# Experts in three passes: the first sequence's 256 places, the other 384, and seven tiles by a table

## The chip, the cores and the metric

One core of a Trainium2 chip runs the whole program. The metric is the time of one execution on the device in microseconds (us). The kernel before takes 456.01 us, the median of three runs (455.99 to 456.18). All cycles and idle times below come from one profiled execution of it.

## The reference: what is computed

A small language-model tower of one block, over 2 sequences of 1024 tokens with 128 features (2048 tokens, 16 tiles of 128). Token embeddings with a gate, then two layers of a selective scan with 16 states per feature, then a layer with 8 experts of which each token takes two. Only the last part changes:

```
logits = xf @ Wr + br;  probs = softmax(logits)        # xf: the normalised rows, 2048 x 128
topk_p, topk_i = top_k(probs, 2)
cap = ceil(1.25 * 2048 * 2 / 8)                         # 640 places in each expert
pos  = how many of the earlier (token, choice) pairs went to the same expert
keep = pos < cap                                        # later ones are dropped
expert_in[e, pos] = xf[token]                           # for the kept ones
h = gelu(expert_in @ W1[e] + b1[e])                     # 128 -> 512
expert_out = h @ W2[e] + b2[e]                          # 512 -> 128
y[token] = sum over its kept choices of expert_out * normalised weight
```

The output is the sum of the embeddings, the scan layers' result and `y`.

## The kernel before, in words

Each engine has its own instruction stream, written out by hand, and semaphores tie the streams together. An engine works through its stream in order, so an instruction that waits holds up everything behind it on that engine. SyncE's and GpSimd's streams issue DMAs in the same way.

**Front.** GpSimd gathers the embeddings, masks half of them (L450), fills a zero tile (L452), makes the selection matrix by three selects over 3968 columns (L454, helper L439) and some constants, of which `iota_e` (L457) is the last. SyncE writes the zero tile over the two buffers in DRAM that the expert layer scatters into: `x_rows` (L369, 5120 rows of 130 words) and `y_tok` (L370, two results of 128 words per token). Meanwhile VectorE combines the embedding's experts (`combine`, L795) and computes moments; between them stands `shift` (L808), a tiny operation on 4 columns, which ScalarE's normalising (L540) waits for. The normalised rows are transposed and go into the first projections.

**Scan.** Four phases: two layers times two sequences. In each, 16 states pass through VectorE's scan (L973) and GpSimd's products (L465 and L473), with rows that SyncE broadcasts from DRAM into a ring of 16 slots of the tile `big` (L386).

**Router.** It runs in three turns (`ROUTED`, L72): the first sequence's 8 tiles while the last phase ends, and the second sequence's in two turns of 4 tiles after it. `router(r)` on VectorE finds the two best experts per token and counts per partition (L905). TensorE's `positions(r)` turns the counts into positions by two matmuls (L1218). VectorE computes the place of each (token, choice) pair, `expert * 640 + position` (L921 to L926), or a place out of bounds for dropped ones. GpSimd then scatters the normalised rows, one indirect DMA for each tile and choice, 32 in all (L492). Each row carries its token number and its first choice in two more columns.

**Experts.** When all 32 have landed (`scattered`, L402), SyncE loads the first experts' rows, 640 of them as 5 tiles; a partition holds 5 consecutive rows. TensorE transposes the 5 tiles (L1276), VectorE copies them out of PSUM (L1008, L1012), TensorE computes the hidden layer in 4 chunks of 128 features (`hidden`, two matmuls of 320 columns a chunk, L1286), ScalarE applies bias and GELU (L690), TensorE computes 5 tiles of the output in two parts of 2 and 3 tiles (`outputs`, L1296), VectorE adds the bias (L1030), and GpSimd scatters the rows into `y_tok` (L504), to the token's first or second result, as `destinations` (L1018 to L1024) tells; empty places have a destination out of bounds. Weights and rows have two buffers each, and SyncE loads the next ones as these come free (L405 to L412). The loops over experts run in the engines. TensorE's order is in `expert` (L1300): the next expert's transposes and first hidden chunk come ahead of the current outputs. All matmuls of a program line `mm` show as L1060.

**End.** When all scatters into `y_tok` have landed, SyncE and ScalarE load both results of each token (`load_choice`, L318), and VectorE, with ScalarE and GpSimd for the last group, adds them with their weights (L1047, L698, L510), and SyncE stores the output.

A float32 matmul shows as two records in the trace, a transpose as one.

Of the kernel before, what the change touches and what calls it, by code (L numbers as in the profile page):

```python
# [18 lines left out]
ALU = mybir.AluOpType  # L19
# [22 lines left out]
def tower_kernel(nc, ids, emb_gate, tok_w, tok_b, A_log, W_B, b_B, W_C, b_C, W_dt, b_dt,  # L42
# [14 lines left out]
    ROWS = NE * CAP  # L57
    ST = CAP // P
# [15 lines left out]
    assert ROWS % P == 0 and CAP % P == 0 and NSPLIT * NS == 32  # L74
# [8 lines left out]
    with ctx:  # L83
# [62 lines left out]
        def bank(i, n=1):  # L146
# [7 lines left out]
        zero = big[:, 4:14, :].rearrange("p a b -> p (a b)")[:, 0:ROWS * (D + 2) // P]  # L154
# [3 lines left out]
        o0 = 3 * L  # L158
        w1b = [flat[:, o0 + i * FF:o0 + (i + 1) * FF] for i in range(2)]
        w2b = [flat[:, o0 + (2 + i) * FF:o0 + (3 + i) * FF].rearrange("p (c d) -> p c d", d=D) for i in range(2)]  # L160
        o1, XW = o0 + 4 * FF, ST * (D + 2)
        xb = [flat[:, o1 + i * XW:o1 + (i + 1) * XW].rearrange("p (t c) -> p t c", c=D + 2) for i in range(2)]
        o2 = o1 + 2 * XW
        xeT = [flat[:, o2 + i * CAP:o2 + (i + 1) * CAP] for i in range(2)]
        ob = [flat[:, o2 + (2 + i) * CAP:o2 + (3 + i) * CAP].rearrange("p (t d) -> p t d", d=D) for i in range(2)]
        o3 = o2 + 4 * CAP
        hid = [flat[:, o3 + i * FC * CAP:o3 + (i + 1) * FC * CAP].rearrange("p (f c) -> p f c", f=FC) for i in range(2)]
# [18 lines left out]
        is_second = sb("is_second", [P, ST])  # L186
        dest = sb("dest", [P, ST])
        dest_i = [sb(f"dest_i{i}", [P, ST], U32) for i in range(2)]

# [7 lines left out]
         z2T_ready, z2T_copied, logits_ready, shifted, exped, counted, pos_ready, idx_made, scattered,  # L197
# [9 lines left out]
            z2T_ready z2T_copied logits_ready shifted exped counted pos_ready idx_made scattered  # L207
# [5 lines left out]
        w_in = [sem(f"w_in{i}") for i in range(2)]  # L213
        rows_in = [sem(f"rows_in{i}") for i in range(2)]
        rows_out, outputs_free = sem("rows_out"), sem("outputs_free")
# [80 lines left out]
        HID_RING, OUT_RING = 2, 2  # L296
# [18 lines left out]
        PARTS = ((0, ST // 2), (ST // 2, ST))  # L315
# [9 lines left out]
        def part_psum(a):  # L325
            return bank(6 + a)[:, 0:(PARTS[a][1] - PARTS[a][0]) * D].rearrange("p (t d) -> p t d", d=D)

# [17 lines left out]
        def _(sp):  # L345
# [23 lines left out]
            sp.dma_start(x_rows.rearrange("(p n) d -> p (n d)", p=P), zero).then_inc(zeroed, 16)  # L369
            sp.dma_start(y_tok.rearrange("(p n) d -> p (n d)", p=P), zero[:, 0:TOPK * T * D // P]).then_inc(zeroed, 16)  # L370
# [19 lines left out]
            rows_v = x_rows.rearrange("(e p t) c -> p e t c", p=P, e=NE)  # L390

            def load_weights(e, i):
                sp.dma_start(w1b[i], W1[:, e, :]).then_inc(w_in[i], 16)
                sp.dma_start(w2b[i].rearrange("p c d -> p (c d)"), W2[:, e, :]).then_inc(w_in[i], 16)

            def load_rows(e, i):
                sp.dma_start(xb[i], rows_v[:, e, :, :]).then_inc(rows_in[i], 16)

            sp.wait_ge(g_ready, H_RING + NS * NPH)
            for i in range(2):  # L400
                load_weights(i, i)
            sp.wait_ge(scattered, 16 * TOPK * NT)  # L402
            for i in range(2):
                load_rows(i, i)
# [951 lines left out]
```

## Time and profile before

| | us |
|---|---|
| median of three runs | 456.01 |
| the profiled execution, device time | 455.49 |
| its span in the trace | 453.7 |
| TensorE busy (share of the span) | 313.9 (69%) |
| VectorE busy | 314.7 (69%) |
| GpSimd busy | 319.5 (70%) |
| ScalarE busy | 185.3 (41%) |
| first expert's first transposes | 346.71 |
| last expert matmul ends | 430.10 |
| loads of `y_tok` issued | 436.11 |

The device time holds 1.8 us that lie around the span. A busy share is a mean over stages that have different limits, so it is read by stretch. The row of the granted TensorE clock gives it in tenths of full speed for 40 slices of 11.34 us each; in tables by stretch 1.00 is the full 2.4 GHz and 0.50 is 1.2 GHz. In the chain of waits each piece is what the end of the program was waiting for at that time. In timelines a bracket gives the engine's idle time before the instruction and what ended it.

### The profile page before, as it was taken

How to read it: one execution, taken by the hardware profiler on the slowest of the kernel's cores; microseconds unless marked ns; L12 is line 12 of the kernel's file. 1: busy time of each engine (PE TensorE's matmuls, PEld its weight loads, DVE VectorE, ACT ScalarE, POOL GpSimd, SP SyncE). 2: the span in 40 equal slices, each digit the busy share in tenths (PEclk: the TensorE clock that was granted, in tenths of full speed). 3: DMA queues.
4: the chain of work that ended last, by engine and by line, in shares of the span. 5: the costliest groups of instructions: out<-in, count | busy, mean ns of one | idle time of the engine just before them, and what ended most of it. 6: DMA issues, size and time to landing. Idle time of an engine off the chain costs nothing.

```text
span 453.7 us, 4060 instructions
## 1 busy us (share of the span) xinstructions
PE 313.9 (69%) x1120; PEld 171.7 (38%) x1120; DVE 314.7 (69%) x568; ACT 185.3 (41%) x240; POOL 319.5 (70%) x212
## 2 busy tenths in 40 slices
PE   0199553788779785997779875966103999999800
PEld 0155321333234332342223333525102777888600
DVE  6568849999999999999999999746800223222116
ACT  1014585337638474583637731262100333332202
POOL 6759804999999996999979996547671155544522
PEclk9999985699889998899988989996555999999955
DMA  4511838986997089941998100211112144342043
GB/s 92 110 19 59 363 70 293 361 289 165 297 382 203 12 213 325 346 135 24 287 382 290 48 0 0 60 58 53 36 34 69 34 123 134 96 134 68 17 135 147
DMA packets 37369, 67.65 MB, mean 149 GB/s; under 512 B 7660, under 2 KB 8245, under 8 KB 37095
## 3 DMA queue, kind: packets, MB, share of 16 engines
q1 hardware_dynamic: 33958, 61.82, 43.2%
q0 software_dynamic: 2816, 4.57, 3.5%
q10 hardware_dynamic: 576, 1.05, 0.7%
q8 instruction: 7, 0.11, 0.1%
q14 instruction: 12, 0.09, 0.1%
HBM read 57.59 MB, written 11.08 MB: 151 GB/s over the span
## 4 chain that ended last, share of the span: by engine, by line
PE 35%; DVE 25%; issue 15%; ACT 11%; DMA 7%; POOL 5%; SPq 2%; ACTq 0%; DVEq 0%; POOLq 0%; PEldq 0%
PE ps L1060 33%; DVE h_ring L973 9%; DVE ps L960 5%; ACT a_ring L654 3%; POOL x_rows L492 2%; DMA big<-in_W 2%; POOL g_ring L473 2%; DMA a_ring<-y_tok 2%; SPq L358 1%; DVE tok L795 1%; DVE h_ring L1047 1%; DVE du L946 1%; DVE ps L944 1%; ACT dt L602 1%; ACT work L615 1%
## 5 line engine op out<-in xcount | busy, mean ns | idle before, releaser
L473 POOL TENSOR_TENSOR g_ring<-h_ring,big 128x1024 f32<-128x1024 f32 x64 | 149.0, 2350 | 12.4 <-DVE h_ring L973 9.0
L1060 PE MATMUL ps<-g_ring,ident 128*128 128x512 f32 x256 | 130.8, 645 | 0.0
L973 DVE TENSOR_TENSOR_SCAN h_ring<-a_ring,ps 128x1024 f32<-128x1024 f32 x40 | 90.8, 2280 | 0.8
L1060 PE MATMUL ps<-big 128*128 128x128 f32 (+1 forms) x448 | 76.1, 328 | 3.2 <-ACT big L690 1.0
L504 POOL DMA_INDIRECT y_tok<-big,dest_i x40 | 38.9, 971 | 53.7 <-DVE big L1030 39.4
L1060 PEld LDWEIGHTS ps<-g_ring,ident 128*128 128x128 f32 x256 | 53.3, 209 | 56.4 <-issue 49.5
L465 POOL TENSOR_TENSOR a_ring<-du,big 128x1024 f32<-128x1024 f32 x24 | 56.4, 2352 | 19.9 <-DVE du L946 15.1
L1060 PEld LDWEIGHTS ps<-big 128*128 128x128 f32 x448 | 60.1, 194 | 16.6 <-issue 5.8
L1060 PE MATMUL ps<-split,sel 96*128 96x512 bf16 x112 | 37.7, 398 | 41.4 <-DVE h_ring L973 38.7
L690 ACT ACTIVATE big<-ps,b_sb 128x640 f32<-128x640 f32 x32 | 25.4, 794 | 74.4 <-PE ps L1060 74.4
L973 DVE TENSOR_TENSOR_SCAN h_ring<-ps,a_ring 128x1024 f32<-128x1024 f32 x24 | 54.5, 2270 | 1.3 <-ACT ps L651 1.3
L651 ACT ACTIVATE ps<-dt,negA 128x1024 f32<-128x1024 f32 x24 | 26.8, 1118 | 55.5 <-DVE h_ring L973 55.4
L960 DVE TENSOR_TENSOR ps<-du,ps 128x1024 f32<-128x1024 f32 x40 | 48.0, 1214 | 1.7 <-PE ps L1060 1.6
L492 POOL DMA_INDIRECT x_rows<-big,into x32 | 31.3, 977 | 19.5 <-DVE into L926 10.3
L654 ACT ACTIVATE a_ring<-dt,negA 128x1024 f32<-128x1024 f32 x40 | 44.5, 1137 | 0.2
L1030 DVE TENSOR_TENSOR big<-ps,b_bc 128x256 f32<-128x256 f32 (+1 forms) x16 | 7.9, 491 | 44.3 <-PE ps L1060 44.3
L1060 PEld LDWEIGHTS ps<-split,sel 96*128 96x128 bf16 x112 | 8.9, 101 | 76.7 <-DVE h_ring L973 54.0
L1060 PE MATMUL ps<-tokw,big 128*128 128x512 f32 (+1 forms) x64 | 24.1, 486 | 0.0
L434 POOL DMA_INDIRECT big<-in_emb_gate,idx x16 | 15.4, 965 | 6.7 <-issue 4.3
L1276 PE MATMUL ps<-ident,big 128*128 128x128 f32 x40 | 6.3, 292 | 19.8 <-DMA big<-x_rows 19.8
L1012 DVE COPY big<-ps 128x640 f32<-128x640 f32 x7 | 5.8, 825 | 19.3 <-PE ps L1276 19.3
L795 DVE SCALAR_TENSOR_TENSOR tok<-ps,oh,tok 128x128 f32<-128x128 f32 x64 | 17.1, 339 | 2.1 <-ACT tok L554 2.1
(161 smaller groups left out, 343.3 us busy)
## 6 DMA issues: line engine op xcount, KB each, us to landing
big<-bc_dram SPq DMA_DIRECT2D x88, 512.0 KB, 11.6
big<-in_W SPq DMA_DIRECT2D x16, 256.0 KB
x_rows<-big SPq DMA_DIRECT2D x1, 2600.0 KB, 9.8
big<-x_rows SPq DMA_DIRECT2D x8, 325.0 KB, 3.0
y_tok<-big SPq DMA_DIRECT2D x1, 2048.0 KB, 14.0
a_ring<-y_tok SPq DMA_DIRECT2D x4, 256.0 KB, 5.3
a_ring<-y_tok ACTq DMA_DIRECT2D x4, 256.0 KB, 6.3
out<-h_ring SPq DMA_DIRECT2D x4, 256.0 KB, 2.4
```

The source lines that it names most:

```text
L434: v.indirect_dma_start(emb[:, j, :], None, emb_gate, bass.IndirectOffsetOnAxis(ap=idx[:, j:j + 1], axis=0)).then_inc(emb_in[h], 16)
L465: v.tensor_tensor(a_ring[:, u % GU, :], du[:, u // NS % 2, :], row_slot(u, 0), ALU.mult)\
L473: v.tensor_tensor(g_ring[:, u % GU, :], h_ring[:, u % GU, :], row_slot(u, 1), ALU.mult)\
L492: v.indirect_dma_start(x_rows, bass.IndirectOffsetOnAxis(ap=into[:, k, j:j + 1], axis=0), z2[:, j, :], None, bounds_check=ROWS - 1, oob_is ...
L504: v.indirect_dma_start(y_tok, bass.IndirectOffsetOnAxis(ap=dest_i[e % 2][:, t:t + 1], axis=0), ob[e % 2][:, t, :], None, bounds_check=TOPK ...
L651: v.activation(bank(2 * (n % 2), 2), step, ACT.Exp, scale=scale).then_inc(a_ready, 1)
L654: v.activation(a_ring[:, n % GU, :], step, ACT.Exp, scale=scale).then_inc(a_ready, 1)
L690: v.activation(hid[i][:, f, :].rearrange("p (a b) -> p a b", a=2), bank(2 * (f % 2), 2).rearrange("p (a b) -> p a b", a=2)[:, :, 0:CAP // ...
L795: ins = v.scalar_tensor_tensor(tok[:, j, :], y, oh[:, j, e:e + 1], tok[:, j, :], ALU.mult, ALU.add)
L960: v.tensor_tensor(bank(2 * (n % 2), 2), du[:, p % 2, :], bank(2 * (n % 2), 2), ALU.mult)\
L973: v.tensor_tensor_scan(h_ring[:, n % GU, :], decay, added, 0.0, ALU.mult, ALU.add)\
L1060: return v.matmul(out_ap, lhsT, rhs, start=start, stop=stop)
```

## The change

Each expert's places are now 640 + 256 = 896 in `x_rows` (`SPAN`): 256 for the first sequence, and after them those of the second. An expert's rows of the first sequence start at its base; the second sequence's base lies later by `room` = max(0, 256 - count of the first sequence), so that its rows always start at place 256 or later. Work comes in 23 units: 8 of two tiles (each expert's first 256 places), 8 of three tiles (places 256 to 639), and `N_OVER` = 7 of one tile, for rows that lie beyond place 640. Which expert and which rows such a tile takes is computed on VectorE as a table of two integers per tile (`over_table`); SyncE reads them into registers and loads that tile's rows, weights and biases from there. 7 is the most that 2048 later pairs can need.

The loads of the first pass wait for the first sequence's 16 scatters alone (`scattered[0]`), those of the second for the other 16 (`scattered[1]`). All 8 experts' weights stay in the tile `big` and are loaded as its slots come free in the last phase of the scan; the third pass loads its weights over those of the first seven experts, each after that expert's second unit. The copies of the transposed rows move from VectorE to ScalarE. There are 8 output buffers and 3 row buffers. The engine loops are written out. The zero tile is a third of `x_rows` (7296 rows now) and is written three times.

```diff
-    ROWS = NE * CAP
-    ST = CAP // P
+    FIRST = 2 * P
+    SPAN = CAP + FIRST
+    SPARE = NE * SPAN
+    ROWS = SPARE + P
+    LATE = 2 * T // NSEQ
+    N_OVER = max(a + 2 * b for b in range(NE + 1) for a in range(NE + 1 - b)
+                 if a * (CAP - FIRST + 1) + b * (CAP - FIRST + P + 1) <= LATE)
+    UNITS = ([(e, 0, FIRST // P) for e in range(NE)] + [(e, FIRST, (CAP - FIRST) // P) for e in range(NE)]
+             + [(None, t, 1) for t in range(N_OVER)])
+    OB_RING, XB_RING = 8, 3
+    OVER = 2 * NE
...
         def load_choice(engine, k):
-            engine.wait_ge(rows_out, 16 * ST * NE)
+            for q in range(len(UNITS) - OB_RING, len(UNITS)):
+                engine.wait_ge(rows_out[q % OB_RING], 16 * tiles_in_slot(q))
...
+        def rows_bank(q, n):
+            return bank(6 + q % 2)[:, 0:n * P]
+        def out_bank(q, n):
+            return bank(4 + q % 2)[:, 0:n * D].rearrange("p (t d) -> p t d", d=D)
...
-            sp.dma_start(x_rows.rearrange("(p n) d -> p (n d)", p=P), zero).then_inc(zeroed, 16)
-            sp.dma_start(y_tok.rearrange("(p n) d -> p (n d)", p=P), zero[:, 0:TOPK * T * D // P]).then_inc(zeroed, 16)
+            for n, rows in ((3, x_rows), (2, y_tok)):
+                v_ = rows.rearrange("(p n w) d -> p n (w d)", p=P, n=n)
+                width = v_.shape[2]
+                sp.dma_start(v_, zero[:, None, 0:width].broadcast_to([P, n, width])).then_inc(zeroed, 16)
...
+            for e in range(NE):
+                wait_row_used(sp, ROWS_USED[3 + e - NS])
+                sp.dma_start(wts[e][:, 0:FF], W1[:, e, :]).then_inc(w_in[e], 16)
+                sp.dma_start(wts[e][:, FF:2 * FF], W2[:, e, :]).then_inc(w_in[e], 16)
+            def load_rows(q):
+                e, s0, n = UNITS[q]
+                if q == 0:
+                    sp.wait_ge(scattered[0], 16 * TOPK * TPS)
+                if q == NE:
+                    sp.wait_ge(scattered[1], 16 * TOPK * TPS)
+                if q == OVER:
+                    sp.wait_ge(table_ready, 1)
+                if q >= XB_RING:
+                    sp.wait_ge(xeT_ready, q - XB_RING + 1)
+                    sp.wait_ge(dest_ready, q - XB_RING + 1)
+                if q >= OVER:
+                    r0 = sp.value_load(over_i[0:1, 1, s0:s0 + 1], min_val=0, max_val=SPARE)
+                    rows = x_rows[bass.ds(r0, P), :]
+                else:
+                    rows = x_rows[e * SPAN + s0:e * SPAN + s0 + n * P, :]
+                sp.dma_start(xb[q % XB_RING][:, 0:n, :], rows.rearrange("(p t) c -> p t c", p=P))\
+                    .then_inc(rows_in[q % XB_RING], 16)
+            def load_over(t):
+                if t == 0:
+                    sp.wait_ge(table_ready, 1)
+                e = sp.value_load(over_i[0:1, 0, t:t + 1], min_val=0, max_val=NE - 1)
...
+                sp.wait_ge(out_psum, NE + t + 1)
...
+            for q in range(len(UNITS)):
+                load_rows(q)
+                if 0 <= q - 13 < N_OVER:
+                    load_over(q - 13)
@@ GpSimd @@
+            for q, (_, _, n) in enumerate(UNITS):
+                pool.wait_ge(dest_ready, q + 1)
+                pool.wait_ge(out_copied, q + 1)
+                for t in range(n):
+                    v.indirect_dma_start(y_tok, bass.IndirectOffsetOnAxis(ap=dest_i[q % OB_RING][:, t:t + 1], axis=0),
+                                         ob[q % OB_RING][:, t, :], None, bounds_check=TOPK * T - 1, oob_is_err=False)\
+                        .then_inc(rows_out[q % OB_RING], 16)
@@ ScalarE @@
+            copy_rows(0)
+            copy_rows(1)
+            gelus(0)
+            for q in range(len(UNITS)):
+                if q + 2 < len(UNITS):
+                    copy_rows(q + 2)
+                if q + 1 < len(UNITS):
+                    gelus(q + 1)
@@ VectorE, router(r) @@
+                dve.wait_ge(base_ready, min(r, 1) + 1)
+                for k in range(TOPK):
+                    own.mark(v.tensor_tensor(own_base[:, k, js, :], ohk[:, k, js, :], bc_e(base[:, min(r, 1), :]), ALU.mult))
+                own.need(own.count)
+                own.mark(v.tensor_reduce(start[:, :, js], own_base[:, :, js, :], AX.X, ALU.add))
...
+            def destinations(q):
+                e, t, n = UNITS[q]
+                wait_rows_in(dve, q)
+                if q >= OB_RING:
+                    dve.wait_ge(rows_out[q % OB_RING], 16 * tiles_in_slot(q - OB_RING))
...
+            destinations(0)
+            destinations(1)
+            for q in range(len(UNITS)):
+                output(q)
+                if q == TABLE_AT:
+                    over_table()
+                if q + 2 < len(UNITS):
+                    destinations(q + 2)
@@ TensorE, positions(r) @@
+                mm(count_bank[:, HALF - NE:HALF], ones_bf[:, :], cum[:, :, js.stop - 1])
...
+            def hidden(q):
+                n = UNITS[q][2]
+                pe.wait_ge(xeT_copied, q + 1)
+                wait_weights(pe, q)
+                for f in range(FC):
+                    if q > 0:
+                        pe.wait_ge(hid_ready, FC * (q - 1) + f + 1)
+                    mm(bank(f)[:, 0:n * P], w1_of(q)[:, f * P:(f + 1) * P], xeT[q % 2][:, 0:n * P]).then_inc(hid_psum, 1)
...
+            rows_in_(0)
+            rows_in_(1)
+            hidden(0)
+            for q in range(len(UNITS)):
+                if q + 2 < len(UNITS):
+                    rows_in_(q + 2)
+                if q + 1 < len(UNITS):
+                    hidden(q + 1)
+                outputs(q)
```

`TABLE_AT` is 3. `over_table` is 15 small VectorE operations that depend on each other: the rows of each expert beyond place 640, their tiles, a running sum of them, and by comparison with it the expert and first row of each of the 7 tiles. `load_over` also loads the two biases of the tile's expert before the weights. `wait_row_used` waits until the scan has used the row that lay in a slot.

## Rows read from the trace of the kernel before

**Rows 1.** The page: busy us by engine; granted clock in tenths by slice.
```profile
PE 313.9 (69%) x1120; PEld 171.7 (38%) x1120; DVE 314.7 (69%) x568; ACT 185.3 (41%) x240; POOL 319.5 (70%) x212
...
PEclk9999985699889998899988989996555999999955
```

**Rows 2.** Table by stretch, TensorE alone: from:to, length, busy (instructions), clock, DMA share, GB/s.
```profile
327.00:346.00 19.00, 0.00 (x0) 0.50 0.15 46
...
353.00:354.00 1.00, 1.00 (x4) 0.70 0.00 0
```

**Rows 3.** Chain of waits, 290 us to the end: start, us, what.
```profile
341.46 2.18 DMA x_rows<-big,into
343.66 3.00 DMA big<-x_rows
346.71 1.34 PE ps L1276 x5
...
375.92 5.82 PE ps L1060 x44
...
385.83 7.96 PE ps L1060 x52
```

**Rows 4.** Timeline of GpSimd, 300 to 325 us: start, us, instruction, count, idle before.
```profile
300.31 1.12 POOL L492 DMA_INDIRECT x_rows<-big,into  x1 [8.64 <-DVE into L926]
...
319.64 0.97 POOL L492 DMA_INDIRECT x_rows<-big,into  x1 [0.30 <-issue]
```

**Rows 5.** Timeline of the experts, 365 to 380 us, all engines.
```profile
369.48 0.42 DVE L1030 TENSOR_TENSOR big<-ps,b_bc 128x256 f32<-128x256 f32 x1 [3.18 <-PE ps L1060]
...
374.00 0.71 PE L1276 MATMUL ps<-ident,big 128*128 128x128 f32 x5
...
379.19 0.42 DVE L1030 TENSOR_TENSOR big<-ps,b_bc 128x256 f32<-128x256 f32 x1 [3.04 <-PE ps L1060]
```

**Rows 6.** Timeline of the end of the experts, 424 to 437 us, all engines.
```profile
425.37 4.73 PE L1060 MATMUL ps<-big 128*128 128x128 f32 x40 [0.98 <-ACT big L690]
427.46 0.43 DVE L1030 TENSOR_TENSOR big<-ps,b_bc 128x256 f32<-128x256 f32 x1 [5.21 <-PE ps L1060]
428.72 0.97 POOL L504 DMA_INDIRECT y_tok<-big,dest_i  x1 [2.84 <-DVE big L1030]
...
436.11 1.76 SPq L323 DMA_DIRECT2D a_ring<-y_tok  x4
```

**Rows 7.** Timeline of GpSimd, 38 to 55 us.
```profile
38.68 4.43 POOL L452 MEMSET big<- 128x5200 f32 x1
43.08 11.44 POOL L439 TENSOR_SCALAR_AFFINE_SELECT sel<-sel 128x3968 bf16<-128x3968 bf16 x3
```

**Rows 8.** Timeline of VectorE, the same stretch.
```profile
39.79 0.16 DVE L808 SCALAR_TENSOR_TENSOR rstd<-mv,rstd 128x4 f32<-128x4 f32 x1 [0.98 <-ACT rstd L526]
...
46.48 0.32 DVE L808 SCALAR_TENSOR_TENSOR rstd<-mv,rstd 128x4 f32<-128x4 f32 x1 [1.03 <-ACT rstd L526]
...
53.29 1.24 DVE L808 SCALAR_TENSOR_TENSOR rstd<-mv,rstd 128x4 f32<-128x4 f32 x1 [0.98 <-ACT rstd L526]
```

**Rows 9.** DMA issues by line: count, KB each, us from issue to landing.
```profile
y_tok<-big SPq DMA_DIRECT2D x1, 2048.0 KB, 14.0
```

**Rows 10.** Timeline of SyncE's DMA issues, 60 to 85 us.
```profile
63.18 22.99 SPq L386 DMA_DIRECT2D big<-bc_dram  x18
```

**Rows 11.** Timeline of the router's last turn, 326 to 328 us: TensorE, then VectorE.
```profile
326.66 0.21 PE L1060 MATMUL ps<-cum,ones_bf 128*128 128x32 bf16 x1 [4.56 <-DVE cum L905]
...
326.93 0.28 DVE L918 TENSOR_TENSOR own_pos<-ohk,ps 128x32 f32<-128x32 f32 x2
327.25 0.22 DVE L920 TENSOR_REDUCE posk<-own_pos 128x8 f32<-128x64 f32 x1
```

**Rows 12.** ScalarE: two copies of 128 columns (timeline); GELUs of 640 by shape (groups).
```profile
28.87 0.62 ACT L554 ACTIVATE tok<-ps,oh 128x128 f32<-128x128 f32 x2 [5.89 <-PE ps L1060]
...
L690 ACT ACTIVATE big<-ps,b_sb 128x640 f32<-128x640 f32 x32 | 25.4, 794 | 74.4 <-PE ps L1060 74.4
```

More of the change, by code:

```diff
@@ L73, in tower_kernel @@
     N_LOADS = 14
[L74 removed]
+    assert ROWS % P == 0 and CAP % P == 0 and FIRST == 2 * P and NSPLIT * NS == 32 and N_OVER <= NE
     x_rows = nc.dram_tensor("x_rows", [ROWS, D + 2], F32, kind="Internal").ap()
@@ L185, in tower_kernel @@
         into = sb("into", [P, TOPK, NT], U32)
-        is_second = sb("is_second", [P, ST])
-        dest = sb("dest", [P, ST])
-        dest_i = [sb(f"dest_i{i}", [P, ST], U32) for i in range(2)]
+        base = sb("base", [P, NSEQ, NE])
+        own_base = sb("own_base", [P, TOPK, NT, NE])
+        start = sb("start", [P, TOPK, NT])
+        room = sb("room", [P, NE])
+        late = sb("late", [P, 4, NE])
+        passed = sb("passed", [P, 2, N_OVER, NE])
+        over = sb("over", [P, 4, N_OVER])
+        over_e = sb("over_e", [P, N_OVER])
+        over_i = sb("over_i", [P, 2, N_OVER], I32)
+        iota_t = sb("iota_t", [P, N_OVER])
+        is_second = sb("is_second", [P, WIDEST])
+        dest = sb("dest", [P, WIDEST])
+        dest_i = [sb(f"dest_i{i}", [P, WIDEST], U32) for i in range(OB_RING)]
         (ids_in, tok_in, weights_in, wbc_in, wbc_zero, idx_ready, consts_ready, zero_ready, zeroed, negA_ready,
@@ L1026, in output @@
-            def output(e, i):
-                destinations(e, i)
-                for a, (t0, t1) in enumerate(PARTS):
-                    dve.wait_ge(out_psum, 2 * e + a + 1)
-                    v.tensor_tensor(ob[i][:, t0:t1, :], part_psum(a),
-                                    b2_bc[:, bass.ds(e, 1), :].broadcast_to([P, t1 - t0, D]), ALU.add)\
-                        .then_inc(out_copied, 1)
-            with dve.Fori(0, NE // 2 - 1) as k:
-                for i in range(2):
-                    e = 2 * k
-                    rows_next(e + i + 1, 1 - i)
-                    output(e + i, i)
@@ L1300, in expert @@
-            def expert(e, i):
-                for f in range(1, FC - 1):
-                    hidden(e, i, f)
-                rows_in_(e + 1, 1 - i)
-                hidden(e, i, FC - 1)
-                hidden(e + 1, 1 - i, 0)
-                outputs(e, i)
-            rows_in_(0, 0)
-            hidden(0, 0, 0)
-            with pe.Fori(0, NE // 2 - 1) as k:
-                for i in range(2):
-                    expert(2 * k + i, i)
-            expert(NE - 2, 0)
-            for f in range(1, FC):
-                hidden(NE - 1, 1, f)
@@ new lines, in outputs @@
+            def outputs(q):
+                n = UNITS[q][2]
+                pe.wait_ge(hid_ready, FC * (q + 1))
+                if q >= 2:
+                    pe.wait_ge(out_copied, q - 1)
+                elif q == 1:
+                    pe.wait_ge(idx_made, len(ROUTED))
+                for t in range(n):
+                    for f in range(FC):
+                        last = mm(out_bank(q, n)[:, t, :], hid[q % 2][:, f, t * P:(t + 1) * P], w2_of(q)[:, f, :],
+                                  f == 0, f == FC - 1)
+                last.then_inc(out_psum, 1)
```

219 lines of the change are left out of this document (114 added, 105 removed).

## The prediction

> **What bounds the kernel now.** I read the page's summary first [rows 1]: no engine is busy for more than 70% of the span, so there are stages with different limits, and the granted clock says where to look: it stands at 5 or 6 tenths in four slices between 306 and 352 us, where TensorE had little to do. The table by stretch [rows 2] makes that exact: from 327 to 346 us TensorE does nothing at all. The chain of waits [rows 3] says why: it runs through GpSimd's scatters into `x_rows`, the landing of the last one, the load of the first expert's rows, and only then the first transposes at 346.71 us. GpSimd's own rows [rows 4] show the 32 scatters, the 16 of the first sequence from 300.31 to 320.61 us, the last of the second from 341.46 [rows 3], one per 1.276 us. After that TensorE is the bound: an expert takes 9.71 to 9.73 us (two like outputs of neighbouring experts begin at 369.48 and 379.19, [rows 5]). The end is a serial chain [rows 6]: last matmul at 430.10, VectorE's bias, three scatters, their landing, and the loads of `y_tok` at 436.11. From there to the end of the span are 17.6 us, which nothing in the change touches. The profiled execution took 455.49 us, 0.5 us under the median of 456.01; I sum against the former and add 0.5.
>
> **The front.** The zero tile shrinks from 5200 to 2470 columns (7296 x 130 / 128 / 3). Its fill took 4.43 us [rows 7], so it should take 2.1, and the three selects behind it begin 2.3 us earlier. In [rows 8] VectorE's tiny L808 takes 0.16 us while the fill runs, but 0.32 at 46.48 and 1.24 at 53.29, and both times ends where a select of 3.81 us ends (46.9 and 54.5). I read it as a wait for the running select. The selects' ends move to 44.6, 48.4 and 52.2: the second L808 then waits 1.6 us more, and the third, by then behind the last select, 1.1 less. ScalarE's normalising, and so the first projection, hangs on it: +0.5 us. If the selects don't hold the second one up, the third's 1.1 go: -1.1; if the third still waits, +1.6. The Trainium skill (SBUF — State Buffer, "SBUF: two separate sides") says that a VectorE operation with two SBUF inputs and a GpSimd operation that reads SBUF exclude each other for a whole instruction. The rows agree, the fill, which reads nothing, having held nothing up; by that rule the term is the +0.5, without it the -1.1. More is zeroed, 5.9 MB for 4.76, issued at 40.8 for 43.1: the second fill landed 14.0 us after its issue [rows 9], 14.4 after the first's, so 5.9 MB take 17.9 and land at 58.7, ahead of the row loads at 63.18 [rows 10] that wait for them. Nothing; if that cover went, each us late is a us.
>
> **The weights.** All 16 loads of 256 KB are issued as the last scans free their slots, where two a turn went before. At the rate of the zeroing 4.2 MB take 12.7 us: even if they began at the first scatter, 300.31, they would be in by 313, and the first use is at 328. Nothing is lost.
>
> **The router.** Each turn gains two products and a reduction, and a few small operations for the bases. In turn 0 VectorE waits for TensorE's counts and then for ScalarE, over 2 us each, and hides them. In turns 1 and 2 nothing does: 0.28 + 0.22 us by the like pair [rows 11], 0.5. Turn 1's delays turn 2; turn 2's own falls behind the counts that TensorE waits for. An extra matmul of 0.2 us [rows 11] stands ahead of the first transposes. Together +0.7; nothing in it can shorten the turn, so 0 below, twice that above.
>
> **TensorE's start.** The first 16 scatters land 2.18 us after the last one's start [rows 3, 4], at 321.8; the load took 3.0 us [rows 3], so unit 0's rows are in at about 325, units 1 and 2 some 0.4 behind each other. TensorE's counts end at 326.9 [rows 11]; +0.5 and +0.7 give 328.1 for the first transposes, for 346.71: 18.6 us earlier. Rows are late only if the load takes 3 us more.
>
> **TensorE's work.** Per tile of 128 rows, at full clock: transposes 0.71/5 = 0.142 [rows 5]. The 44 records in 5.82 us (4 of 320 columns, 40 of 128) and the 52 in 7.96 (12 and 40) [rows 3] give 0.267 and 0.119 us each; 16 of the former and 40 of the latter an expert are 0.854 and 0.950 a tile. Sum 1.946, times 5 the period of 9.73: no gaps now. Widths of 256 and 384 cost the same per column. Before 40 tiles, after 16 + 24 + 7 = 47: 91.5 us, 13.7 more. In the 7 single tiles the hidden layer's records are 128 wide and cost the output's 0.119 instead of 0.107: 56 x 0.012 = 0.7. The start is at half clock as it was. It rose between 353 and 354 us [rows 2], so of the dense work from 348.95 on about 4.5 us ran at half, which cost 2.25; with the four first transposes (0.55) and ScalarE's first copy (0.1) 2.9. TensorE ends at 328.1 + 91.5 + 0.7 + 2.9 = 423.2 if nothing holds it up.
>
> **What could hold it up.** ScalarE gets the copies. It needs 0.31 us for 128 columns and 0.79 for a GELU of 640 [rows 12]; between these I estimate 0.4 for a copy of 256 and 0.46 for a GELU: 2.3 us a unit against TensorE's 3.9; at 128 columns 0.31 + 4 x 0.38 = 1.8 against 2.0. VectorE's output and destinations are 0.42 [rows 5] and three operations of 0.2. The table, 15 small chained operations at the 0.22 of [rows 11], is 3.3 to 3.6 us behind the fourth unit; the rows of unit 8 are asked for after it, at about 353.5, and land at 356.5, just when TensorE wants them: 0.3. In the third pass the ring of three leaves little lead: unit 20's rows are asked for after unit 15's output, 1.0 us of VectorE, a register load, 0.4 of issue and 3.0 of flight, against two steps of 2.0: a stall of 0.4 plus the register load, once. No row shows such a load; between nothing and a row load's 3.0 [rows 3] I take 0.6, nearer a DMA's issue (0.44, [rows 6]), as it ends in a register. The Trainium skill (DMA: Bandwidth & Descriptors, "Latency and other measured facts") puts the floor of a tensor load at about 0.6 us; no row here shows it. Sum: 1.3 us; TensorE ends at 424.5. GpSimd is free of `x_rows` at 343.4; 47 scatters at 1.276 are 60 us, to 403.4, and if each of 23 units pays the 0.83 us that lie between VectorE's end and its start [rows 6], to 422.4. So it follows TensorE. Unit 8's destinations wait for unit 0's scatters: landed at 348, wanted at 360.
>
> **The end.** The last unit has one tile: 0.04 to VectorE, 0.3 there (128 columns, under the 0.43 of 256), 0.83 to GpSimd [rows 6], 2.18 to landing [rows 3], 0.2 for eight semaphores instead of one: 3.5 us behind TensorE, for 6.0 now. Loads at 428.0 for 436.11, 8.1 less: 455.49 - 8.1 = 447.4, with the 0.5 **448**.
>
> **Rivals.**
> *The single tiles run as a chain* (0.22). Transposes 0.14, copy 0.4, hidden 0.95, GELU 0.4, output 0.95 and some waits are 3.1 us if nothing overlaps, for 2.0: 7 x 1.1 = 8, so 456, no change; at half of it 452. For it: small operations, a ring of three. Against: each engine's order leaves a unit of lead, and an expert's step now has no gap.
> *SyncE's queue is the bound* (0.08, slower). A tile by table costs it two register loads (v each) and five issues of 0.44 [rows 6], so 2.2 + 2v us, seven times from about 375 us, and the seventh's weights land 3.8 us later. My gain is gone when that passes 431, at v = 2.6; v = 4 gives 375 + 71 + 3.8 = 450, TensorE ends 3 us later, at 453, 28 behind the forecast: 476. Against: a fetched word should be nearer an issue.
> *The first pass does not start early* (0.04, slower). If its rows came only after all scatters, TensorE starts at about 347.4 with 13.7 us more work than now, less 2.5 at the end: 468. For it: one GpSimd queue, and the second half follows at once. Against: the loads of the first pass wait on a semaphore of the first half alone.
>
> **How the numbers follow.** The forecast has 0.62 and a range of its own of 444.5 to 451: below, 1.6 less at the front, 1.3 without stalls and 0.7 without the narrow records; above, some 3 us of waits at unit borders and the upper ends of front and router. The range for 8 in 10 takes in the greater part of the first rival: 444.5 to 454; outside are the slower rivals (0.12), the rest of the first and what I don't see. A measurement here tells no change from 0.2% (0.9 us). Faster: the forecast, 0.2 of the first rival and 0.04 unseen, 0.86; same 0.04 (the first rival in full, or the like); slower 0.10.
>
> **What would show it.** Right: transposes from about 328 us; no idle TensorE from 329 to 346; some 3.9, 5.8 and 2.0 us a unit; the clock full from about 334 on; loads of `y_tok` near 428. Wrong: TensorE idle ahead of single tiles for rows or weights, VectorE idle for ring slots, a first projection more than 0.5 us later than now, or table loads on SyncE several us apart. Another sum would come out if the half clock lasted longer or returned in the third pass.

## The result, and the profile after

The changed kernel takes 445.35 us, the median of four runs (443.75 to 446.28), against 456.00 before: a ratio of 0.9755, with a 95% interval of 0.9732 to 0.9778. The forecast was 448.0, in a range of 444.5 to 454. The profiled execution took 445.65 us, its span 443.9.

The page of the changed kernel, busy us by engine and the granted clock in tenths by slice, shows what became of the hole of [rows 1]:

```profile
PE 324.8 (73%) x1242; PEld 186.2 (42%) x1242; DVE 322.8 (73%) x641; ACT 209.6 (47%) x323; POOL 324.5 (73%) x220
...
PEclk9999886599989998899989998898658999999965
```

TensorE has 10.9 us more to do and the span is 9.8 us shorter. Two slices stay low before the experts, where four did. The low pair in the seventh and eighth slice stood in the kernel before too; the fifth slice, from 44 us, is down from 9 to 8, which is read with the front below.

The timeline of TensorE in the changed kernel (start, us, instruction, count, idle before) has the new stage from its first transposes to its last outputs:

```profile
329.50 1.09 PE L1396 MATMUL ps<-ident,big 128*128 128x128 f32 x4
330.65 3.78 PE L1176 MATMUL ps<-big 128*128 128x256 f32 x8
...
345.98 0.38 PE L1396 MATMUL ps<-ident,big 128*128 128x128 f32 x2
...
349.71 0.38 PE L1396 MATMUL ps<-ident,big 128*128 128x128 f32 x2
...
376.88 0.49 PE L1396 MATMUL ps<-ident,big 128*128 128x128 f32 x3
...
382.47 0.49 PE L1396 MATMUL ps<-ident,big 128*128 128x128 f32 x3
...
408.29 0.27 PE L1396 MATMUL ps<-ident,big 128*128 128x128 f32 x1
...
410.18 0.27 PE L1396 MATMUL ps<-ident,big 128*128 128x128 f32 x1
...
413.44 0.33 PE L1396 MATMUL ps<-ident,big 128*128 128x128 f32 x1 [1.20 <-DMA big<-x_rows]
...
420.08 1.95 PE L1176 MATMUL ps<-big,g_ring 128*128 128x128 f32 x16
```

Read from one unit's transposes to the next: a unit of two tiles takes 3.73 us, one of three 5.59, a single tile 1.89. TensorE's work begins at 329.50 instead of 346.71 [rows 3], ends at 422.03 instead of 430.10 [rows 6], and waits visibly once, ahead of unit 20. The loads of `y_tok` follow at 425.74, where [rows 6] has 436.11:

```profile
425.74 1.76 SPq L352 DMA_DIRECT2D a_ring<-y_tok  x4
```

Term by term, for the profiled execution:

| term | forecast | measured |
|---|---|---|
| first projection against before (56.74) | +0.5 | +2.15 (58.89) |
| from there to the first transposes, against before's end of counts (326.9) | +0.7 | +0.45 |
| first transposes | 328.1 | 329.50 |
| TensorE from there to its end, waits included | 96.4 | 92.53 |
| TensorE's end to the loads of `y_tok` | 3.5 | 3.7 |
| loads to the end of the span | 17.6 | 18.2 |
| device time | 447.4 | 445.65 |

Two terms were off by much, and with opposite signs: the front cost 1.65 us more, and TensorE's work 3.9 us less.

The front is seen in three views of the changed kernel. GpSimd's timeline, the fill and the three selects that follow it:

```profile
38.83 2.16 POOL L520 MEMSET big<- 128x2470 f32 x1
40.95 11.44 POOL L507 TENSOR_SCALAR_AFFINE_SELECT sel<-sel 128x3968 bf16<-128x3968 bf16 x3
```

VectorE's three shifts in the same stretch, which answer to [rows 8]:

```profile
38.92 0.16 DVE L888 SCALAR_TENSOR_TENSOR rstd<-mv,rstd 128x4 f32<-128x4 f32 x1 [0.98 <-ACT rstd L590]
...
45.61 2.92 DVE L888 SCALAR_TENSOR_TENSOR rstd<-mv,rstd 128x4 f32<-128x4 f32 x1 [1.03 <-ACT rstd L590]
...
56.51 0.16 DVE L888 SCALAR_TENSOR_TENSOR rstd<-mv,rstd 128x4 f32<-128x4 f32 x1 [2.47 <-ACT rstd L590]
```

The second ends at 48.53, where the second select ends (40.95 + 2 x 3.81 = 48.58), as forecast. It began 0.9 us sooner than before, and so waited 2.6 us more, not 1.6, for the same end. The rest of the loss is TensorE's, in its timeline and in the table by stretch (from:to, length, busy, clock, DMA share, GB/s):

```profile
50.75 0.38 PE L1176 MATMUL ps<-split,sel 96*128 96x512 bf16 x1 [3.04 <-DVE tok L875]
...
58.89 3.66 PE L1176 MATMUL ps<-hT,wbc 128*128 128x512 f32 x4 [3.05 <-ACT hT L610]
```
```profile
52.00:54.00 2.00, 2.00 (x6) 0.51 1.00 424
```

TensorE stood idle for 3.04 us, and the granted clock fell to 1.2 GHz (0.51) while it worked through the last group of the embedding's experts. So in this execution TensorE lost clock too, behind the wait of a small operation of VectorE.

### The profile page after: what moved, and what is told of

It is laid out like the page before. It is cut to its first block, busy times and chain, and to the rows that moved or that the text cites. A ratio compares the mean times of both kernels' runs of the same rounds, so it can differ in the third digit from the quotient of the medians.

```text
span 443.9 us, 4509 instructions
## 1 busy us (share of the span) xinstructions
PE 324.8 (73%) x1242; PEld 186.2 (42%) x1242; DVE 322.8 (73%) x641; ACT 209.6 (47%) x323; POOL 324.5 (73%) x220
## 4 chain that ended last, share of the span: by engine, by line
PE 37%; DVE 27%; issue 13%; POOL 9%; ACT 8%; DMA 4%; SPq 1%; ACTq 0%; DVEq 0%; POOLq 0%; PEldq 0%
PE ps L1176 35%; DVE h_ring L1094 10%; POOL g_ring L542 6%; DVE ps L1081 4%; ACT a_ring L718 3%; DMA a_ring<-y_tok 2%; DVE tok L875 1%; POOL a_ring L534 1%; DVE h_ring L1163 1%; PE ps L1396 1%; DVE du L1067 1%; DVE ps L1065 1%; ACT dt L666 1%; POOL big L502 1%; DVE rstd L888 1%
## 5 line engine op out<-in xcount | busy, mean ns | idle before, releaser
L1176 PE MATMUL ps<-g_ring,ident 128*128 128x512 f32 x256 | 129.2, 639 | 0.0
L1176 PE MATMUL ps<-big 128*128 128x256 f32 (+2 forms) x184 | 46.7, 398 | 0.0
L1176 PEld LDWEIGHTS ps<-big,g_ring 128*128 128x128 f32 x376 | 44.9, 192 | 2.5
L1176 PE MATMUL ps<-big,g_ring 128*128 128x128 f32 x376 | 45.5, 275 | 0.0
L762 ACT ACTIVATE g_ring<-ps,b_sb 128x256 f32<-128x256 f32 (+1 forms) x64 | 32.9, 528 | 5.6 <-PE ps L1176 3.8
L568 POOL DMA_INDIRECT y_tok<-du,dest_i x24 | 23.4, 973 | 16.7 <-DVE dest_i L1138 11.2
L1176 PEld LDWEIGHTS ps<-big 128*128 128x128 f32 x184 | 31.2, 198 | 8.6 <-ACT big L753 0.4
L568 POOL DMA_INDIRECT y_tok<-dt,dest_i x23 | 22.4, 973 | 16.9 <-DVE dest_i L1138 11.9
L753 ACT ACTIVATE big<-ps 128x256 f32<-128x256 f32 (+2 forms) x23 | 9.0, 390 | 36.5 <-PE ps L1396 36.4
L1146 DVE TENSOR_TENSOR du<-ps,b_bc 128x256 f32<-128x256 f32 (+1 forms) x8 | 3.9, 491 | 30.4 <-PE ps L1176 30.4
```

What stands on the lines that cost most here:

```text
L568: v.indirect_dma_start(y_tok, bass.IndirectOffsetOnAxis(ap=dest_i[q % OB_RING][:, t:t + 1], axis=0), ob[q % OB_RING][:, t, :], None, bound ...
L753: v.activation(xeT[q % 2][:, 0:n * P], rows_bank(q, n), ACT.Copy).then_inc(xeT_copied, 1)
L762: v.activation(hid[q % 2][:, f, 0:n * P], bank(f)[:, 0:n * P], ACT.Gelu, bias=bias)\
L1176: return v.matmul(out_ap, lhsT, rhs, start=start, stop=stop)
```

## The experiments

Each ratio compares a run with the kernel before on the same chip. r1 to r4 ran on one chip, r5 to r8 on a second and r9 to r12 on a third; on the first two the kernel before took 456.37 and 455.81 us, which matters where r5, r6 and r8 are set against r1 and r4.

**r1. The changed kernel again.**

> The changed kernel once more, as the base line for the other runs on this chip: 445.4 us, the first projection (first 128x512 matmul on wbc) near 58.9 us, TensorE at half clock between 52 and 54 us. If the late projection was chance of one execution, it stands near 56.7 here.

Measured 444.49 us, 443.12 to 446.12 over six runs. The profiled execution was the fastest, 443.12. Its first projection and its table by stretch:

```profile
57.28 1.99 PE L1176 MATMUL ps<-hT,wbc 128*128 128x512 f32 x4 [3.22 <-ACT hT L610]
```
```profile
52.00:54.00 2.00, 2.00 (x12) 1.00 1.04 440
```

The second shift waits again (2.22 us), TensorE idles for 2.32 us before its next matmul, but the clock stays full, and the first projection is 0.54 us later than before: the forecast's +0.5. So the front's price has more than one size. Of the profiled executions with a wait of over 2 us, r1 and r5 kept the clock after idle times of 2.32 and 2.20 us and projected at 57.28 and 57.27; the first one, r6 and r10 lost it after 3.04, 3.02 and 3.13 and projected at 58.89, 59.82 and 59.92. The first one lost the least of the three: its clock was still at 1.00 from 50 to 52 us, where r6 and r10 had 0.50. The changed kernel's runs spread over 2.5 us in the first series and 3.0 in this one. That the clock is the cause of the spread rests on two of its executions, 445.65 at the half clock and 443.12 at the full one, of whose 2.53 us 1.63 stand at the first transposes (329.50 and 327.87); it was not isolated.

**r2. The old length of the fill.**
```diff
-            v.memset(zero, 0.0).then_inc(zero_ready, 1)
+            v.memset(zero_wide, 0.0).then_inc(zero_ready, 1)
```
(`zero_wide` has 5200 columns)

> The fill of the zero tile covers 5200 columns again (2470 are used), nothing else differs. Theory (the shorter fill moved the three selects forward, so that VectorE's second shift now waits for a whole rest of a select, TensorE idles 3 us and comes back at half clock): the second shift falls from 2.9 us to 0.3 to 1.2, TensorE keeps its full clock to 52 us, the first projection comes 1.5 to 2.5 us earlier, and so does the end: 443 to 444 us. Rival (the front's delay is chance or has to do with more bytes zeroed): no change, 445.4 within 0.5.

Measured 443.59 us, in a narrow 443.05 to 444.04. VectorE's second and third shift:

```profile
45.63 1.36 DVE L889 SCALAR_TENSOR_TENSOR rstd<-mv,rstd 128x4 f32<-128x4 f32 x1 [0.98 <-ACT rstd L591]
53.48 1.23 DVE L889 SCALAR_TENSOR_TENSOR rstd<-mv,rstd 128x4 f32<-128x4 f32 x1 [0.98 <-ACT rstd L591]
```

They end at 46.99 and 54.71, again where selects end (43.26 + 3.81 and + 11.44), and the projection begins at 56.93, TensorE having kept its clock to 54. That is 2 us before the first execution's and 0.35 before r1's. The median is 0.9 us under r1's, less than the 1.5 to 2.5 expected, and the intervals of the two ratios (0.9700 to 0.9748, 0.9722 to 0.9779) overlap: the mechanism shows in the rows, its mean price is not settled by this run.

**r3. The shift with one SBUF tensor as input.**
```diff
-                v.scalar_tensor_tensor(rstd[:, 2, js], mv[:, js, 0], -1.0, rstd[:, 0, js], ALU.mult, ALU.mult)\
-                    .then_inc(shift_ready, 1)
+                for j in range(TPG * g, TPG * (g + 1)):
+                    last = v.tensor_scalar(rstd[:, 2, j:j + 1], mv[:, j, 0:1], rstd[:, 0, j:j + 1], -1.0,
+                                           ALU.mult, ALU.mult)
+                last.then_inc(shift_ready, 1)
```

> VectorE's shift of 4 columns is written as four operations of one column with a scalar per partition, so each has one SBUF tensor as input where it had two. The selects stay where they are. Theory (only an operation with two SBUF inputs waits for a running select): no shift lasts over 0.5 us, the first projection comes about 2.5 us earlier than with the change, near 56.2, and the time is 442.5 to 443.5. Rival (any VectorE operation of this kind, or its scalar operand, waits for the select just as well): one of the four lasts 2 to 3 us and the time stays at 445 to 446.

Measured 441.94 us (ratio 0.9695, 0.9670 to 0.9720), somewhat under what was expected. The selects stand as in the changed kernel; the four operations of a shift together:

```profile
45.95 0.57 DVE L889 TENSOR_SCALAR rstd<-mv,rstd 128x1 f32<-128x1 f32 x4 [0.98 <-ACT rstd L590]
53.01 0.57 DVE L889 TENSOR_SCALAR rstd<-mv,rstd 128x1 f32<-128x1 f32 x4 [0.98 <-ACT rstd L590]
```

The first four of these run beside the second select (44.53 to 48.34) and do not wait for it, and the projection begins at 55.79. Nor is it the kind of operation alone. `combine` uses the same one, with one of its two tensors in PSUM, and beside the first select of the changed kernel its eight took no longer than beside the fill (2.15 us, from 39.00):

```profile
42.46 2.12 DVE L875 SCALAR_TENSOR_TENSOR tok<-ps,oh,tok 128x128 f32<-128x128 f32 x8
```

Hence the wait belongs to an operation with two tensors in SBUF, not to VectorE. The rule of the Trainium skill that the prediction drew on (SBUF — State Buffer, "SBUF: two separate sides") names just this difference, and the runs agree with it. 2.55 us under r1: the wait was there before the change too, and without it the front is faster than the old one.

**r4. Four row buffers as well.**
```diff
-    OB_RING, XB_RING = 8, 3
+    OB_RING, XB_RING = 8, 4
```

> The shift as in the run before, and four row buffers instead of three. Theory (the one gap of 1.37 us of TensorE ahead of unit 20 is the row ring): the gap goes, so 1.2 to 1.4 us less than the run before, 441 to 442. Rival (it is SyncE's queue, with its two register loads and five issues a tile, that is late): the gap stays above 0.8 us and the time within 0.6 of the run before.

Measured 440.79 us (ratio 0.9658, 0.9633 to 0.9683), 1.15 under r3. The intervals of r3 and r4 overlap, so the gain is read from the rows: TensorE's timeline no longer has a wait between single tiles; around unit 20 they stand 1.89 and 1.90 us apart:

```profile
409.27 0.27 PE L1398 MATMUL ps<-ident,big 128*128 128x128 f32 x1
...
411.17 0.27 PE L1398 MATMUL ps<-ident,big 128*128 128x128 f32 x1
...
413.06 0.27 PE L1398 MATMUL ps<-ident,big 128*128 128x128 f32 x1
```

So a buffer removes the gap. What it was made of is in the chain of waits of the changed kernel (start, us, what): the register load (L456), the issue and flight of the rows' load, and ahead of them SyncE's work for the tile before (L466 to L474).

```profile
408.80 0.33 SPq L472
409.23 0.38 SPq L474
...
409.71 0.27 SPq L456
410.01 0.15 SPq L456
...
410.42 2.97 DMA big<-x_rows
```

From the register load's start to the DMA's flight are 0.71 us; I had taken 0.6 and 0.4 for the two. The chain leads through SyncE's queue, whose issues for the tile before end at 409.61. The ring came free at nearly the same time, when VectorE had the destinations of unit 17, at 409.54:

```profile
409.39 0.15 DVE L1138 CAST dest_i<-dest 128x1 uint32<-128x1 f32 x1
```

So either would have kept TensorE waiting in the changed kernel. A fourth buffer also lets the queue run one unit further ahead, and this run does not tell the two apart.

**r5. The first pass waits for all scatters.**
```diff
                 if q == 0:
                     sp.wait_ge(scattered[0], 16 * TOPK * TPS)
+                    sp.wait_ge(scattered[1], 16 * TOPK * TPS)
```

> The changed kernel, except that the first load of rows waits for all 32 scatters. Theory (most of the gain is that the first pass runs beside the second half's scatters): the first transposes move from 329.5 to about 349.6 us (last scatter's start near 344.2, 2.18 to landing, 0.2, 3.0 of load) and the time from 445 to 463 to 466, slower than the kernel before. Rival (the gain comes from denser work of TensorE and the shorter end, and an early first pass is paid back by later waits): 450 to 456.

Measured 464.74 us, a ratio of 1.0199 (1.0169 to 1.0230), slower than before. TensorE's first transposes:

```profile
347.71 1.35 PE L1397 MATMUL ps<-ident,big 128*128 128x128 f32 x4 [18.83 <-DMA big<-x_rows]
```

The early start is worth some 20 us of the changed kernel's time (464.74 - 444.49; 20.4 by the ratios of r5 and r1); without it the change loses time. It is not paid back by later waits: from the first transposes to the end of the span are 114.5 us here and 114.4 in the changed kernel.

**r6. Without the third pass.**
```diff
-             + [(None, t, 1) for t in range(N_OVER)])
+             )
```

> The changed kernel without its seven units by table (rows beyond place 640 are not computed). Theory (each costs TensorE 1.89 us, plus the one gap of 1.37): 14.6 us less of TensorE, and 2.8 more behind its end as the last unit has three tiles; 11.8 less, 432 to 434 us. Rival (single tiles run as chains whose waits are spread over the pass): over 16 us less; or (they run in the shadow of GpSimd's scatters): under 8.

Measured 433.13 us: 11.4 less than r1 (12.1 by the ratios), where 7 x 1.89 + 1.37 - 2.8 gives 11.8. In the two profiled executions TensorE's work, from the first transposes to its end, is 77.87 us for 92.53, and the loads of `y_tok` come 3.6 us later behind it. The single tiles neither run as chains nor in anyone's shadow. With this input the output is right without them too: their 11 to 12 us are paid for inputs that have rows beyond place 640.

**r7. The kernel before, with earlier transposes.** The 96.4 us forecast for TensorE's work were 92.5. Its tiles cost 1.863 us (5.59/3), mine 1.946, a fifth of the old period. I suspected that the period held a wait.
```diff
-                for f in range(1, FC - 1):
-                    hidden(e, i, f)
+                hidden(e, i, 1)
                 rows_in_(e + 1, 1 - i)
+                hidden(e, i, 2)
                 hidden(e, i, FC - 1)
```

> The kernel before, with the next expert's transposes one hidden chunk earlier, so that VectorE's copy of 0.82 us lies beside two chunks of 1.08 instead of one. Theory (the expert's period of 9.71 us held a gap of about half a us, TensorE waiting for that copy, which my sum of 1.946 a tile took for work): 0.4 to 0.6 us an expert, 3 to 4 us less, 452.3 to 453.3. Rival (the records of 128 columns really took 0.119 us and there is no gap): 456 within 0.5.

Measured 455.91 us against 455.81, a ratio of 0.9995 (0.9978 to 1.0012): no change. Two experts' outputs stay as far apart as in [rows 5]:

```profile
370.28 0.42 DVE L1030 TENSOR_TENSOR big<-ps,b_bc 128x256 f32<-128x256 f32 x1 [4.27 <-PE ps L1060]
...
379.93 0.42 DVE L1030 TENSOR_TENSOR big<-ps,b_bc 128x256 f32<-128x256 f32 x1 [4.04 <-PE ps L1060]
```

Either there was no gap, or something else ended no earlier than the copy. r9 to r12 answer that.

**r9. The same, with half of each GELU left out** (the second half of the hidden columns is not computed).
```diff
-                        v.activation(hid[i][:, f, :].rearrange("p (a b) -> p a b", a=2),
-                                     bank(2 * (f % 2), 2).rearrange("p (a b) -> p a b", a=2)[:, :, 0:CAP // 2],
+                        v.activation(hid[i][:, f, 0:CAP // 2],
+                                     bank(2 * (f % 2))[:, 0:CAP // 2],
```

> The kernel before with the early transposes of r7, and ScalarE's GELU takes only the first 320 of each chunk's 640 columns (the second half of the hidden layer is not computed). Theory (in r7 the gap of some 0.35 us an expert did not go but moved: with the copy out of the way TensorE waits for the GELU of two chunks before, as a chunk's bank pair comes free only then): with a GELU of about 0.54 us for 0.79 the gap goes, the period falls from 9.7 to about 9.35 us and the time by 2.5 to 3, to 453. Rival (there is no gap, a tile simply costs 1.94 us with these shapes): 455.9 within 0.6.

Measured 455.63, ratio 0.9992 (0.9974 to 1.0010): no change again, though each GELU fell to 0.53 us. The chain of waits of this run names what I had passed over:

```profile
384.14 3.21 DMA big<-in_W
...
387.48 6.88 PE ps L1060 x48
```

The next expert's weights are asked for when an expert's outputs end, need two issues and 3.2 us of flight, and TensorE's first hidden chunk begins 0.12 us behind their landing. The chain of the kernel before has the same piece ahead of every second expert: just above the 7.96 us row in [rows 3], among the lines left out there.

**r11 and r12. Without the loads of weights in the loop**, with r7's order and with the old one (all experts use the first two experts' weights).
```diff
-                    sp.wait_ge(out_psum, 2 * e + 2 * (i + 1))
-                    load_weights(e + i + 2, i)
...
-                    pe.wait_ge(w_in[i], 16 * (e - i) + 32)
+                    pe.wait_ge(w_in[i], 32)
```

> r7 (the kernel before with the early transposes) without the loads of weights in the loop: all experts compute with the first two experts' weights, so the other six experts' results are not the reference's. Theory, formed after r7 and r9 left the period at 9.65 to 9.75 us (an expert's period is set by its weights: outputs end, two issues, 3.3 us of flight, the next expert's first hidden chunk, outputs; as all variants so far kept): the period falls to 9.3 to 9.4 us, the time by 2 to 3 us, to 453 to 454. Rival (these shapes cost TensorE 1.94 us a tile, no wait involved): 455.9 within 0.6.

> The same leaving out, in the kernel before's own order. Theory (weights and the copy of the transposed rows bind within 0.2 us of each other there): the period falls less than in r11, to 9.45 to 9.6 us, and the time by 1 to 2 us, to 454 to 455. Rival (the weights alone): as r11, 453 to 454.

Measured 454.79 (0.9962, 0.9946 to 0.9978) and 455.02 us (0.9971, 0.9954 to 0.9988), against 456.18. Outputs in r11, then in r12:

```profile
371.40 0.43 DVE L1028 TENSOR_TENSOR big<-ps,b_bc 128x256 f32<-128x256 f32 x1 [3.99 <-PE ps L1058]
380.96 0.43 DVE L1028 TENSOR_TENSOR big<-ps,b_bc 128x256 f32<-128x256 f32 x1 [3.99 <-PE ps L1058]
```
```profile
370.03 0.42 DVE L1028 TENSOR_TENSOR big<-ps,b_bc 128x256 f32<-128x256 f32 x1 [2.91 <-PE ps L1058]
379.60 0.42 DVE L1028 TENSOR_TENSOR big<-ps,b_bc 128x256 f32<-128x256 f32 x1 [2.89 <-PE ps L1058]
```

The period is 9.57 us in both, where the kernel before has 9.78 in the mean of its six middle experts (359.66 to 418.34): without the wait for weights an expert takes 0.21 us less, 1.2 to 1.4 us in all. r12 came out in size as expected. r11 fell less than expected, and the two orders do not differ, as the expectations had them do.

Five tiles at the changed kernel's 1.863 us are 9.32, so 0.25 us an expert are left, and the traces show where. TensorE waits once an expert for something else, ahead of the next expert's first hidden chunk. In r11 it is the GELU of two chunks before, after which that chunk's PSUM banks may be written again; PEld is TensorE's loading of weights, which starts the chunk:

```profile
376.77 0.79 ACT L688 ACTIVATE big<-ps,b_sb 128x640 f32<-128x640 f32 x1 [0.83 <-PE ps L1058]
377.61 0.57 PEld L1058 LDWEIGHTS ps<-big 128*128 128x128 f32 x3 [0.41 <-ACT big L688]
```

In r12 it is VectorE's copy of the transposed rows, until 376.12. The profile names nothing there, but the chunk waits for three things only, and the weights lay ready and the GELU had ended at 375.65:

```profile
375.30 0.82 DVE L1010 COPY big<-ps 128x640 f32<-128x640 f32 x1 [2.14 <-PE ps L1274]
...
376.26 0.57 PEld L1058 LDWEIGHTS ps<-big 128*128 128x128 f32 x3 [0.43 <-issue]
```

So weights, copy and GELU stand close behind each other in the old kernel, the weights last. r7 and r9 shortened the others alone, and so changed nothing. The rest is work at the same price in both kernels: between waits, records of 128 columns start 0.112 us apart, of 256 0.215, of 320 0.269, of 384 0.322.

**r8. TensorE kept busy ahead of the experts** (with the shift and the row buffers of r4).
```diff
             for r in range(1, len(ROUTED)):
                 logits(r)
+                for _ in range(2 * r + 1):
+                    mm(bank(0)[:, 0:2 * P], ident[:, :], tokw[:, 0:2, :].rearrange("p e d -> p (e d)"))
                 positions(r)
```

> The run with the four-column shift and four row buffers, plus 3 and 5 matmuls of 256 columns on constants while TensorE waits for the router's second and third turn; their result is overwritten. Theory (the experts' first 5 to 6 us run at half clock because TensorE did little before): the granted clock is 1.00 by the first transposes or within 2 us of them, and the time falls from 440.8 by 1.5 to 2.9, to 438 to 439.3. Rival (the clock falls again before the transposes, and the extra matmuls stand ahead of the counts): 440.8 to 442.

Measured 440.07 us for r4's 440.79, but as a ratio to the kernel before, 0.9660 (0.9630 to 0.9691), it is no faster than r4, and less than expected. The runs fall into two groups, 438.5 to 439.1 and 441.0 to 442.2. In the profiled execution, the fastest, the table by stretch shows the clock full before the first transposes at 326.32:

```profile
325.00:326.00 1.00, 0.61 (x2) 0.84 0.02 8
326.00:327.00 1.00, 0.73 (x7) 1.00 0.14 41
```

There the experts' start at half clock is saved: from the first transposes to the end of TensorE's work are 88.55 us, for 90.98 in r4's profiled execution. An execution of the other group was not profiled, so whether the clock fails to rise in time there stays open, as does the mean gain.

**r10. The short fill alone, in the kernel before.**
```diff
-            sp.dma_start(x_rows.rearrange("(p n) d -> p (n d)", p=P), zero).then_inc(zeroed, 16)
+            v_ = x_rows.rearrange("(p n w) d -> p n (w d)", p=P, n=2)
+            sp.dma_start(v_, zero[:, None, :].broadcast_to([P, 2, v_.shape[2]])).then_inc(zeroed, 16)
```
(the zero tile has 2600 columns, and `y_tok` is written in the same way)

> The kernel before with one part of the change alone: the zero tile has half its columns (2600) and is written twice to each buffer. Theory (the shorter fill moves the selects forward under the second shift, and where the clock falls TensorE takes its next matmuls at half speed): the second shift lasts about 2 us for 0.32, the third 0.2 for 1.2, the first projection begins 0.5 us later at full clock and 2 to 3 later at half, and the time is 456.5 to 458.5, with a spread of 2 us or more. Rival (a front that ends later is made up for in the scan): 455.9 within 0.5.

Measured 457.74 us, ratio 1.0039 (1.0020 to 1.0059), spread 456.19 to 460.70. Shift, TensorE and clock in its profiled execution (459.38 us):

```profile
45.27 3.07 DVE L810 SCALAR_TENSOR_TENSOR rstd<-mv,rstd 128x4 f32<-128x4 f32 x1 [0.98 <-ACT rstd L528]
```
```profile
50.55 0.59 PE L1062 MATMUL ps<-split,sel 96*128 96x512 bf16 x1 [3.13 <-DVE tok L797]
```
```profile
52.00:54.00 2.00, 2.00 (x6) 0.50 0.65 274
```

A fill made 2.2 us shorter costs this kernel 1.9 us in the median. That is the front's price without the rest of the change; only the zeroing in two parts comes with the fill.

## Why the prediction came out as it did

- **The early start** was right in mechanism and size: forecast 18.6 us earlier, measured 17.2 (329.50 for 346.71) and, where the clock held, 18.8 (327.87, r1). r5 shows that it carries the whole gain.
- **The front** had the right mechanism and too small a price. The second L808 ended where forecast (48.53 for 48.4). But the step "the second L808 then waits 1.6 us more" took before's arrival of the shift at 46.48 as fixed; it comes between 45.27 and 46.32 in the profiled executions with the shorter fill, and where it comes earlier, TensorE idles longer (3.13 us against 2.20). And the sum stopped at VectorE: it did not ask what clock TensorE would have afterwards. Where the clock held, +0.5 was met; where it fell, the term was 2.15 to 3.2 and outside my bounds of -1.1 to +1.6.
- **TensorE's work** was mis-sized: 96.4 forecast, 92.5 measured. The failing step is "Sum 1.946, times 5 the period of 9.73: no gaps now". There was a gap. By the starts of the records, the kernel before lost 0.37 to 0.60 us at each of six experts' first hidden chunk, at every second one with the weights on the chain of waits, as here:

```profile
385.83 6.34 PE L1060 MATMUL ps<-big 128*128 128x320 f32 x46 [0.33 <-DMA big<-in_W]
```

The sum met the period by luck. Its pieces were durations, and the last record of a stretch runs on beside the first of the next: 0.71 us for five transposes that start 0.109 apart, 5.82 and 7.96 for stretches that each end 0.16 behind the next one's start and begin with a record 0.10 us longer. That made some 0.44 us an expert too much, about as long as the gap. By starts a tile is 1.863 us, in the old kernel without its gaps as in the new one, and 47 times the difference of 0.083 is the 3.9 us. The smaller terms nearly cancelled: 0.2 for the narrow records' 0.7, and 3.4 for the start's 2.9, as the clock rose between 335 and 336 us and not at 334. I had written of the weights "Nothing is lost", and not counted what is won.
- **The single tiles**: 1.89 us each forecast as 2.0, one gap of 1.37 ahead of unit 20 forecast as 0.4 + 0.6. The chain rival fell with r6, and so, by the trace, did the rival of SyncE's queue as a bound of the whole pass: the register load takes under 0.7 us, not 2.6. The queue's issues for the tile before, which the sum of the gap left out, ended with the ring and cost nothing more.
- **Router, ScalarE, GpSimd, the table**: +0.45 for +0.7; no wait of TensorE for copies, for GELU, for ring slots or for unit 8's rows (0.3 forecast).
- **The end**: 3.7 us for 3.5; after it the old 17.6 became 18.2 here and 17.9 in r1, which I had held fixed.

The two errors cancelled in part: +1.4 at the start of the experts and -3.9 in them. The time in the range is owed to that luck as well as to the mechanism: r2, whose first projection came only 0.2 us later than before, took 443.59, below the range.

r4, the change with a shift in another form and a fourth row buffer, beats both kernels: 440.79 us, 0.9658 of the kernel before.

## What to carry to other kernels

Splitting a batch so that its first half's work begins while the second is still being routed can pay for extra tiles, if every engine's order lets it: here some 20 us (r5) for 11 to 12 (r6). Shortening an operation that nothing waits for can still lose time, by moving what stands behind it under something that waits; look at what runs beside it at its new time. And take a price per tile from the starts of neighbouring instructions in a stretch without waits. Durations overlap and a period holds waits, and here the two errors were equally large, so that a sum seemed to prove that there was no gap.

## What the runs showed of the hardware

- A VectorE operation of 4 columns with two SBUF inputs lasted up to 3.07 us, until the end of a GpSimd select of 3.81 us; as four operations with one tensor each it took 0.57 us in all beside such a select.
- The granted clock behind an idle time of TensorE of 2.2 to 2.3 us stayed at 1.00 in two executions (r1, r5), and with one of 3.0 to 3.1 us it fell to 0.50 or 0.51 in three (the first, r6, r10), at the same place of the program. The same kernel did both.
- At full clock, records of a float32 matmul of 128 columns last 0.27 us and start 0.112 us apart.
- From the start of a register load from SBUF on SyncE to the issue of the DMA that uses the word were 0.71 us.
